# Attention with a gated feed-forward: query blocks in descending order, and a head's own queries projected beside its attention

### What is the reference?

```python
# x: (4, 2048, 4096); 32 query heads, 16 kv heads, head size 128
xn = layernorm(x)
q, k, v = xn @ Wq.T + bq, xn @ Wk.T + bk, xn @ Wv.T + bv   # by heads
w = softmax(causal(q k^T * SCALE))
s = w v                                   # back to (4, 2048, 4096)
base = xn @ base_W.T
rw = the two largest of softmax(xn @ router_W.T), made to sum to 1   # 8 experts, rank 16
inc = sum over experts of ((xn @ lora_A) * rw) @ lora_B
g = silu(base + 2 * inc)
return x + s * g
```

### What was edited?

Within a head the token blocks run from 15 down to 0, and projections make their blocks of 512 tokens from 3 down to 0. When head i's attention begins, its keys, values and the queries of block 3 are there; its other 22 query pieces run beside its own attention. Base tile n of a head (counted in the new order) stands 2 to 8 steps before the step that uses it, in the last head 2. The pieces of a step follow a weight that grows with the block, and queries are placed at least two steps before they are used.

```diff
 def step_of(s):
-    return s // 32, (s % 32) // 2, s % 2
+    return s // 32, 15 - (s % 32) // 2, s % 2
...
+def base_no(i, m):
+    return 16 * i + 15 - m
...
 def build_order():
-    for p in range(1, NH + 1):
-        pieces = []
-        if p < NH:
-            kqv = [("K", p, ts) for ts in range(4)] + [("V", p, ts) for ts in range(4)]
-            kqv += [("Q", p, ts, j) for ts in range(4) for j in range(2)]
-            kqv = [(t, k) for t in kqv for k in range(4)]
-            at = [0, 2, 4] + [10 + 5 * m for m in range(13)]
...
-            per = 3
-        else:
-            pieces = [(("F", p - 1, m), k) for m in range(16) for k in range(2)]
-            per = 1
...
+    kvq = []
+    for p in range(1, NH):
+        tiles = [("K", p, ts) for ts in (3, 2, 1, 0)] + [("V", p, ts) for ts in (3, 2, 1, 0)]
+        tiles += [("Q", p, ts, j) for ts in (3, 2, 1, 0) for j in range(2)]
+        kvq += [(t, k) for t in tiles for k in range(4)]
+    base_at = {}
+    for i in range(NH):
+        for n in range(16):
+            lead = 2 + (6 * n) // 15 if i < NH - 1 else 2
+            base_at.setdefault(max(0, 32 * i + 2 * n - lead), []).append(("F", i, 15 - n))
+    items, late, n = [], [], 0
+    for i in range(NH):
+        stop = min(64 * i + 42, len(kvq))
+        weight = [1.0 + 1.2 * step_of(s)[1] / 16.0 for s in range(32 * i, 32 * i + 32)]
+        base = sum(2 * len(base_at.get(s, [])) for s in range(32 * i, 32 * i + 32))
+        total, placed = stop - n + base, 0
+        for s in range(32 * i, 32 * i + 32):
+            pieces = [(t, k) for t in base_at.get(s, []) for k in range(2)]
+            target = round(total * sum(weight[:s % 32 + 1]) / sum(weight))
+            i2, qb2, j2 = step_of(min(s + 2, NSTEP - 1))
+            due = kvq.index((("Q", i2, qb2 // 4, j2), 3)) if i2 > 0 else 0
+            while n < stop and (placed + len(pieces) < target or s % 32 == 31 or n <= due):
+                pieces.append(kvq[n])
+                n += 1
+            placed += len(pieces)
+            if s > 0:
+                items.append(("T", s - 1, 0))
+            items.append(("S", s))
+            for pos in range(max(3, len(pieces))):
+                if pos < len(pieces):
+                    tile, k = pieces[pos]
+                    items.append(("P", tile, k))
...
+                if pos == 0 and s > 0 and rounds_of(s - 1) == 2:
+                    items.append(("T", s - 1, 1))
+                if pos == 1:
+                    items.append(("X", s))
+                    if s > 0:
+                        items.append(("O", s - 1))
     items.append(("T", NSTEP - 1, 0))
-    items.append(("T", NSTEP - 1, 1))
     items.append(("O", NSTEP - 1))
```

More of the change, by code:

```diff
@@ L26, in step_of @@
 def step_of(s):
-    return s // 32, (s % 32) // 2, s % 2
+    return s // 32, 15 - (s % 32) // 2, s % 2
 def rounds_of(s):
     return 1 if step_of(s)[1] < 8 else 2
+def base_no(i, m):
+    return 16 * i + 15 - m
 def build_order():
-    items = []
-    for p in range(1, NH + 1):
-        pieces = []
-        if p < NH:
-            kqv = [("K", p, ts) for ts in range(4)] + [("V", p, ts) for ts in range(4)]
-            kqv += [("Q", p, ts, j) for ts in range(4) for j in range(2)]
-            kqv = [(t, k) for t in kqv for k in range(4)]
-            at = [0, 2, 4] + [10 + 5 * m for m in range(13)]
[L46 to L50, removed]
-                else:
-                    pieces.append(kqv[n])
-                    n += 1
-            per = 3
-        else:
-            pieces = [(("F", p - 1, m), k) for m in range(16) for k in range(2)]
-            per = 1
[L58 to L76, removed]
@@ new lines, in build_order @@
+    for i in range(NH):
[19 more added lines that the diff above has]
+                    items.append(("P", tile, k))
+                    late = [(c - 1, it) for c, it in late]
+                    while late and late[0][0] <= 0:
+                        items.append(late.pop(0)[1])
+                    if tile[0] == "V" and k == 3:
+                        late.append((2, ("VT", tile[1], tile[2])))
+                if pos == 0 and s > 0 and rounds_of(s - 1) == 2:
[4 more added lines that the diff above has]
+                        items.append(("O", s - 1))
@@ L202, in ring_no, with last_ts, v_ready @@
             return {"K": 4 * i - 1, "V": 4 * i, "Q": 4 * i + 1 + (tile[3] if kind == "Q" else 0)}[kind]
-        def last_tile(kind, i, j=0):
-            return (kind, i, 3, j) if kind == "Q" else (kind, i, 3)
+        def last_ts(i):
+            return 3 if i == 0 else 0
+        def v_ready(i, ts):
+            return max(ROUND[("VT", i, t)] for t in range(ts + 1))
         def block(ts):
@@ L244, in base_piece @@
                     E.wait_ge(sem["lb_in"], 16 * (i + 1))
-                    if i == 0 and m == 0:
+                    if i == 0 and m == 15:
                         E.wait_ge(sem["mid_done"], 4)
@@ L318, in tensor_program @@
                     nk = 128 * (qb + 1)
-                    E.wait_ge(sem["pj_free"], max(ENDS[("K", i, qb // 4)], ENDS[("Q", i, qb // 4, j)]) + 1)
+                    E.wait_ge(sem["pj_free"], max(ENDS[("K", i, qb // 4)], ENDS[("K", i, 0)], ENDS[("Q", i, qb // 4, j)]) + 1)
                     if s == 0:
@@ L342, in tensor_program @@
                     i, qb, j = step_of(s)
-                    E.wait_ge(sem["t_ev"], max(ROUND[("T", s, rounds_of(s) - 1)], ROUND[("VT", i, qb // 4)]) + 1)
+                    E.wait_ge(sem["t_ev"], max(ROUND[("T", s, rounds_of(s) - 1)], v_ready(i, qb // 4)) + 1)
                     if s > 0:
@@ L443, in vector_program @@
                     _, i, m = it[1]
-                    f = 16 * i + m
+                    f = base_no(i, m)
                     E.wait_ge(sem["pj_free"], ENDS[it[1]] + 1)
@@ L450, in vector_program @@
                     i, qb, j = step_of(s)
-                    f = 16 * i + qb
+                    f = base_no(i, qb)
                     E.wait_ge(sem["o_mm"], s + 1)
@@ L472, in evict @@
                 elif kind == "V":
-                    if ts > 0 or i > 0:
-                        E.wait_ge(sem["t_mm"], ROUND[("VT", i, ts - 1) if ts > 0 else ("VT", i - 1, 3)] + 1)
+                    if i == 0 and ts > 0:
+                        E.wait_ge(sem["t_mm"], ROUND[("VT", i, ts - 1)] + 1)
+                    if i > 0:
+                        E.wait_ge(sem["t_mm"], ROUND[("VT", i, ts + 1) if ts < 3 else ("VT", i - 1, last_ts(i - 1))] + 1)
                     nc.scalar.activation(vT[:, :], src[:, :], AF.Identity, bias=bv[:, i:i + 1],
@@ L479, in evict @@
                     if i >= 1:
-                        E.wait_ge(sem["s_mm"], 32 * (i - 1) + 8 * ts + 7 + j)
+                        E.wait_ge(sem["s_mm"], 32 * (i - 1) + 2 * (15 - 4 * ts) + j + 1)
                     n = 8 * j + i
@@ L571, in gpsimd_program @@
                     i = tile[1]
-                    nxt = {("K", i, 3): ring_no(("Q", i, 0, 0)), ("V", i, 3): ring_no(("Q", i, 0, 1)),
-                           ("Q", i, 3, 0): 4 * i + 3, ("Q", i, 3, 1): 4 * i + 4}.get(tile)
+                    nxt = {("K", i, 0): ring_no(("Q", i, 0, 0)), ("V", i, 0): ring_no(("Q", i, 0, 1)),
+                           ("Q", i, 0, 0): 4 * i + 3, ("Q", i, 0, 1): 4 * i + 4}.get(tile)
                     if nxt is None or nxt > 4 * (NH - 1) + 2:
                         continue
-                    group = {("K", i, 3): 16 + i, ("V", i, 3): 24 + i,
-                             ("Q", i, 3, 0): i + 1, ("Q", i, 3, 1): 9 + i}[tile]
+                    group = {("K", i, 0): 16 + i, ("V", i, 0): 24 + i,
+                             ("Q", i, 0, 0): i + 1, ("Q", i, 0, 1): 9 + i}[tile]
                     E.wait_ge(sem["pj_mm"], ENDS[tile] + 1)
                     load_ring(nxt, group)
-                elif it[0] == "P" and it[1][0] == "F" and it[1][2] == 15 and it[2] == 1 and it[1][1] < NH - 1:
+                elif it[0] == "P" and it[1][0] == "F" and it[1][2] == 0 and it[2] == 1 and it[1][1] < NH - 1:
                     E.wait_ge(sem["pj_mm"], ENDS[it[1]] + 1)
```

### Where does the old version spend its time?

One profiled execution on the slowest core, in us unless ns is written; L12 is line 12 of the kernel. 1 busy time (PEld: TensorE's weight loads), 2 busy tenths in 40 slices (PEclk: granted clock), 3 DMA queues, 4 the chain that ended last, 5 costly groups with the idle time before them and its releaser, 6 DMA issues.

```text
span 2044.6 us, 37277 instructions; the slowest of 8 cores (2040.4 to 2044.6 us)
## 1 busy us (share of the span) xinstructions
PE 1875.1 (92%) x14240; PEld 1178.0 (58%) x14240; DVE 805.5 (39%) x1425; ACT 544.6 (27%) x940; POOL 154.9 (8%) x206
## 2 busy tenths in 40 slices
PE   3876789999999999999999999999999999999775
PEld 1322246666666656665666666665666566665654
DVE  1344331344423452344334442345234533444555
ACT  3213301223222232223222322223222222233232
POOL 3000000000000100001000000010000000000000
PEclk9877899999999999999999999999999999999999
DMA  9999632213211332113311321133211332130110
GB/s 145 164 147 164 124 66 45 32 30 54 50 27 17 49 53 34 32 30 54 53 32 30 54 50 24 20 48 53 35 32 29 54 52 33 29 54 11 18 14 11
DMA packets 44857, 104.81 MB, mean 51 GB/s; under 512 B 4240, under 2 KB 38160, under 8 KB 38160
## 3 DMA queue, kind: packets, MB, share of 16 engines
q0 software_dynamic: 43424, 85.54, 27.2%
q1 hardware_dynamic: 1264, 16.89, 4.8%
HBM read 154.39 MB, written 33.55 MB: 92 GB/s over the span
## 4 chain that ended last, share of the span: by engine, by line
PE 83%; DVE 6%; ACT 5%; issue 3%; DMA 2%; POOL 0%; ACTq 0%; DVEq 0%; POOLq 0%
PE pj L228 41%; PE pj L241 21%; PE Tb L337 6%; PE S L327 5%; PE Ob L347 5%; ACT pp L518 3%; DVE xn L383 2%; DVE xn L381 2%; DMA xn<-xb 2%; PE S L303 1%; PE S L271 1%; DVE negm L431 1%; ACT pp L491 1%; PE pj L247 1%; PE S L265 1%
## 5 line engine op out<-in xcount | busy, mean ns | idle before, releaser
L228 PE MATMUL pj<-xn,wr 128*128 128x512 bf16 x3840 | 914.7, 384 | 42.4 <-DVE xn L383 42.3
L228 PEld LDWEIGHTS pj<-xn,wr 128*128 128x128 bf16 x3840 | 360.4, 99 | 431.5 <-issue 76.4
L241 PE MATMUL pj<-wfs,xn 128*128 128x256 bf16 x4096 | 484.6, 273 | 0.0
L241 PEld LDWEIGHTS pj<-wfs,xn 128*128 128x128 bf16 x4096 | 391.5, 98 | 51.1
L518 ACT ACTIVATE pp<-S,negm 128x128 bf16<-128x128 f32 (+15 forms) x256 | 298.6, 1166 | 275.4 <-DVE negm L431 221.1
L431 DVE TENSOR_REDUCE negm<-S 128x1 f32<-128x128 f32 (+15 forms) x256 | 328.7, 1284 | 5.9 <-PE S L328 3.3
L439 DVE COPY pp<-Tb 128x1024 bf16<-128x1024 bf16 (+7 forms) x384 | 204.9, 534 | 277.5 <-PE Tb L337 276.2
L337 PE MATMUL Tb<-idb,pp 128*128 128x128 bf16 x2176 | 183.8, 219 | 48.4 <-ACT pp L518 28.7
L337 PEld LDWEIGHTS Tb<-idb,pp 128*128 128x128 bf16 x2176 | 146.0, 97 | 121.0 <-issue 79.9
L591 POOL DMA_DIRECT2D out<-gt x128 | 108.5, 848 | 1330.2 <-DVE gt L458 1303.9
L529 ACT ACTIVATE th<-pj 128x256 f32<-128x256 f32 x128 | 49.1, 384 | 573.2 <-PE pj L247 573.2
(11 more groups left out here) (65 smaller groups left out, 622.4 us busy)
## 6 DMA issues: line engine op xcount, KB each, us to landing
wr<-wkqv POOLq DMA_DIRECT2D x31, 1024.0 KB, 8.7
xn<-xb POOLq DMA_DIRECT2D x16, 1024.0 KB, 78.6
wfs<-wf POOLq DMA_DIRECT2D x16, 1024.0 KB, 12.9
out<-gt POOLq DMA_DIRECT2D x128, 128.0 KB, 3.1
wfs<-wkqv POOLq DMA_DIRECT2D x2, 1024.0 KB, 50.3
lB<-lBi POOLq DMA_DIRECT2D x8, 64.0 KB, 15.2
out<-xsel SPq DMA_DIRECT2D x8, 58.9
rt<-rti POOLq DMA_DIRECT2D x1, 64.0 KB, 52.9
```

The source lines that it names most:

```text
L228: m = nc.tensor.matmul(dst[:, :], w[:, 128 * ch:128 * ch + 128], xn[:, ch, block(ts)], start=(ch == 0), stop=(ch == NCH - 1))
L241: nc.tensor.matmul(dst, xn[:, ch, 128 * m:128 * m + 128], wfs[:, 256 * ch:256 * ch + 256], start=(ch == 0), stop=False)
```

### How fast was the old version?

| what | before |
|---|---|
| median of runs (lowest to highest) | 2045.84 us (2044.32 to 2145.11) |
| profiled execution: its own time, its span | 2046.16 us, 2044.6 us |
| TensorE busy, whole span | 1875.1 us (92%) |
| TensorE busy in 1590 to 1800 us | 206.25 of 210 us |
| TensorE busy in 1950 to 2000 us | 35.93 of 50 us |
| VectorE busy, ScalarE busy | 805.5 us, 544.6 us |
| TensorE waits from 1850 us on: product for the copy of the transposed weights | 22.4 us, 17 times |
| the same: transposes for exp | 21.3 us, 22 times |
| granted TensorE clock, 330 to 2000 us | 1.00 |

### What did the forecast say?

TensorE was taken to set the pace until about 1878 us, then the last head's chain of scores, maximum, exp, transpose. 35 - 5 + 3 = 33, less a few us for new waits, about 30 us faster: 2015 us, range 2001 to 2033.

### Did it help?

Slower: a run takes 2.5% more time than it did.

The changed kernel takes 2096.84 us (median of 4 runs, 2096.07 to 2098.47) against 2045.44 us before: ratio 1.0254, 95% interval 1.0241 to 1.0266. By the ratio it is about 52 us slower; 30 us faster had been forecast. Some executions are disturbed by the chip whatever the kernel (before: up to 2145.11 us); the ratios, and the differences that go by them, rest on undisturbed ones.

A forecast was written before the change was run, and what follows sets the result against it.

The forecast's parts named there:

- 24 long steps of the last head with two pieces each take 48 x 1.73 + 49 = 132 us, near TensorE's limit: Last head: two pieces in each of 24 long steps, 48 x 1.73 plus about 49 of attention, 132 us.
- The eight shortest steps keep about 3 us each, 24 us: Last head: its eight shortest steps keep about 3 us each, 24 us, making 156 us with the long steps' 132.
- no change was forecast: Last head: 52 pieces instead of 32 take 156 us, what it takes now, so the added 20 are absorbed.
- The first head loses 35 us and gets back 5: First head: 76 pieces; 20 fewer pieces save 35 us, and short steps that may be exposed add 5 us.
- Heads 1 to 6 were taken to stay as they were: Heads 1 to 6: no term of their own in the sum, only a few us for new waits at transitions.
- the forecast mechanism: No work moves away; 20 pieces leave the first seven heads, saving 35 us, and the last head absorbs them.
- 3 less: End of the last head: a one-tile final step instead of 16 tiles shortens last transposes, copies and products by about 3 us.
- The way to slower that was named: Heads 0 to 6: ten short steps each fall about 1 us behind their chain; some 70 us return, near 2085 us; 0.04.

### Why was the prediction wrong?

**Main cause.** In the changed kernel ScalarE's exp stands behind the eviction (tanh and copy) of a tile whose last two pieces now run ahead of it in the same step. ScalarE took its instructions in order: in the last head's first step the maximum was ready at 1895.85 us, and exp began at 1897.80, behind the tanh. So exp waits for about 3.5 us of matmuls (two pieces) and starts 2 to 3 us late in most long steps that end a tile, and TensorE then waits for exp, in that step for 3.04 us. With exp put ahead of the evictions on ScalarE alone, every other engine's order unchanged, the changed kernel took 2013.53 us instead of 2096.84: 83 us.

**The step that failed: 24 long steps of the last head with two pieces each take 48 x 1.73 + 49 = 132 us, near TensorE's limit.** They took 161.4 us, and 136.1 with exp put ahead. The sum took for granted that a piece put beside a step fills its wait for exp. That holds for a piece that exp does not wait for. In the last head, TensorE waited 38.5 us for exp, against 20.8 before, with 20 pieces more to fill the gaps. The head grew by 36.9 us, the 35 us of work it received and nothing saved. The prediction counted TensorE's matmuls and the length of the chain, and didn't write down ScalarE's queue in the new order.

**"The eight shortest steps keep about 3 us each, 24 us".** To the last result they took 33.4 us, and with exp ahead still 32.3. Three us each was low from the start: in the kernel before the eight took 28.2 us. The sum also placed 48 of the head's 52 pieces and gave the other four no time; in the kernel these eight steps hold six pieces, in pairs of two and none. So even with exp ahead the head took 176.8 us, 10 more than the 166.5 before, where no change was forecast; TensorE still waited 12.2 us for exp and 9.2 us for copies in it.

**"The first head loses 35 us and gets back 5."** It lost 8.2. Its waits for exp rose from 1.2 to 18.8 us, and at its end a query tile waited 3.1 us for weights. With exp ahead, the head took 199.1 us, against 218.3 in the old order of blocks with exp also moved forward: 19 us for 20 pieces, with a wait for weights of 7.1 us in it. So even free of the main cause this term was 30 in the sum and 19 on the chip.

**Heads 1 to 6 were taken to stay as they were**, but for a few us. They became 3.8 us longer each, 23 us together, although pieces and matmuls are the same 96 pieces a head. The old order had the same fault in milder form: exp late by about 41.5 us a head, but with a third piece behind nearly always, so that TensorE's named waits were only 3.5 us a head. Moving exp forward in the old order, in these heads and the first, gave about 18 us (2026.99 us, ratio 0.9912).

**What the change is worth without the late exp.** The old order with exp forward in heads 0 to 6 took 2026.99 us, the changed kernel with exp ahead 2013.53: 13.5 us. By heads the first lost 19.2 us, the six after it 2.9, and the last gained 9.5; forecast were 30 less, no change and 3 less. So the direction of the forecast mechanism was right, its size 13.5 instead of 30. The late exp cost 83 us in the changed kernel, against the about 18 that moving it forward gained in the old order, and these 65 us more outweighed it. That 2013.53 us lies close to the forecast 2015 is chance: about 18 us of it come from an order that the forecast didn't touch.

**The way to slower that was named** (short steps of heads 0 to 6 with two pieces fall behind their chain, 2085 us) came near the time and was another mechanism. With the same thin steps and only ScalarE's order turned, heads 1 to 6 fell from 225.5 to 218.5 us on average, below the 221.7 of before.

**The same loss without the change.** In the old kernel, ascending and with no query piece moved, putting both pieces of each base tile of the last head into one step ahead of exp raised the profiled span from 2044.6 to 2100.4 us. So neither the descending order nor the thinner first head is needed for such a loss. Of the last head's 57.6 us there, 20 are waits and 37 are the same matmuls at a lower clock. Every second step had no piece there, so this run shows less of the cause by itself than the one with exp put ahead.

**What stays open.** Heads 1 to 6 gave back 7 us each with exp ahead, and 2.7 in the old order; named waits explain about 5 and 1.1 of these, and most of the rest lies in stretches that the records count as busy, where matmuls' ends are modelled. In the changed kernel the part of the lower clock (0.93 in the last head, 0.94 with exp ahead) wasn't tried apart from the waits.

### What carries over to other kernels?

When work is moved beside a latency chain, write down every engine's queue for one step, not only the busy engine's: an eviction placed ahead of the chain's next link makes the chain wait for the very work that was to hide it. Settle the order on each engine by itself: exp first gained 83 us where the transposes' copies did not stand behind the evictions, and in the old order's last head, where they did, that head grew by 25.5 us (the reason is read from its trace alone). In a profile the sign is an idle engine whose wait names the filler (7.41 us at the tanh of a base tile) while the chain's input is already done.

### What did the runs show of the hardware?

The clock fell in a head whose waits were all short. With whole tiles ahead of exp in the old kernel's last head no wait of TensorE was longer than 2.4 us, yet the granted clock was 0.76 on average over 224 us, a mix of its two levels (1.2 and 2.4 GHz); before, with waits of up to 1.9 us, the clock was 1.00 from 1878 to 2030 us. What set it off isn't shown. What it did: 112.1 us of busy time became 149.1. In the changed kernel, after a wait of 3.12 us for weights in the first head, the next 16 matmuls of 512 columns took 6.54 us, at a granted clock of 0.50 (1.2 GHz):

```profile
514.68 0.22 PE L341 MATMUL S<-maskn,idb 128*128 128x128 bf16 x1
518.02 6.54 PE L241 MATMUL pj<-xn,wr 128*128 128x512 bf16 x16 [3.12 <-DMA wr<-wkqv]
```

At a granted clock of 1.00 (2.4 GHz) such a stretch takes 3.61 us (1888.81 us, same kernel). The Trainium skill, page "TensorE: Matmul & The Clock Gate", section "HAM oscillation — how this bites in real kernels", describes a kernel whose matmuls start at half rate after each wait for data; the trace agrees in kind, and shows it also for a wait within a chain of compute engines: after the 3.04 us at exp, eight transposes took 1.01 us, 0.61 elsewhere.
